# Column filters of the first four channel pairs regrouped by precision part, and the rows of squares added on GpSimd ahead of one product

## The diff under test

For the first four column steps of an image, `column_start` does all the high products of the eight channels, then waits for the low parts of x1, then does the eight low products; it begins when the last high part is there (`x1_last`) and no longer waits for `x1_lo` first. For the squares, GpSimd folds the eight rows of `acc` in three adds, of 256, 128 and 64 columns, each waiting for the one before (`acc_rows`); TensorE waits for the third, and sums the squares with one product in place of eight. The steps 4 to 15 are as they were.

```diff
@@ -206,7 +206,7 @@
 
         names = """weights_in stats_in consts_in bst_done pads setup_chain bias_image bias_hi bias_rest bias_lo bias_rows chunk_norm chunk_hi chunk_lo
             a_chain groups pow0 att1 logits expd
-            conv_done x1_lo sq_done acc_done x1_last x1_sum sums_done group_sums m0_diag g_chain pow1 scale_row
+            conv_done x1_lo sq_done acc_done acc_rows x1_last x1_sum sums_done group_sums m0_diag g_chain pow1 scale_row
             shift_sums s1_done t_hi t_lo s2_done z_hi z_lo m1_done r_full r_hi r_lo m2_full m2_done y2_hi y_hi y_lo
             rp_full rp_hi rp_lo tl_done i1_done i_hi i_lo f_done o_ready""".split()
         S = {n: ctx.enter_context(nc.semaphore(n)) for n in names}
@@ -419,6 +419,25 @@
                            skip_group_check=True)
                 i.then_inc(S["s1_done"], 1)
 
+            def column_start(b, p):
+
+
+                def out(s):
+                    return PS[:, S1_BANKS[s], 0:448].rearrange("p (n c q) -> p n c q", c=2, q=2)
+                for s in range(4):
+                    for j in range(2):
+                        ch = s * 2 + (p * PC + j)
+                        mm(out(s)[:, :, j, :], x1_channel(0, ch), k["colf"][:, 0:224], start=(j == 0), stop=False,
+                           skip_group_check=True)
+                        mm(out(s)[:, 56:112, j, :], x1_channel(0, ch), k["colf"][:, 224:336], start=False, stop=False,
+                           skip_group_check=True)
+                pe.wait_ge(S["x1_lo"], (b + 1) * NCONV)
+                for s in range(4):
+                    for j in range(2):
+                        i = mm(out(s)[:, :, j, :], x1_channel(1, s * 2 + (p * PC + j)), k["colf"][:, 0:224], start=False,
+                               stop=(j == 1), skip_group_check=True)
+                    i.then_inc(S["s1_done"], 1)
+
             def row_step(u, g, used=None, banks=Z_BANKS, lo_wait=None):
 
                 if used is not None:
@@ -661,17 +680,14 @@
                 straight(4, NCONV, conv)
                 pe.wait_ge(S["m0_diag"], b + 1)
                 mm(PS[:, 5, 0:C], ones32[0:C, :], m0d[:], start=True, stop=True)
-                pe.wait_ge(S["x1_lo"], (b + 1) * NCONV)
+                pe.wait_ge(S["x1_last"], b + 1)
                 pe.wait_ge(S["x1_sum"], (b + 1) * NCONV - 1)
-                for s in range(4):
-                    column_step(u0, 0, s, S1_BANKS[s], 0)
+                column_start(b, 0)
                 column_step(u0, 0, 4, S1_BANKS[0], 4)
-                pe.wait_ge(S["acc_done"], (b + 1) * NCONV)
+                pe.wait_ge(S["acc_rows"], (b + 1) * 3)
                 mm(PS[0:C, 1, 0:1], acc_sum[:], ones32[:, 0:1], start=True, stop=True, skip_group_check=True)
-                for r in range(ROWS):
-                    i = mm(PS[0:C, 1, 1:2], acc[:, r * C:(r + 1) * C], ones32[:, 0:1], start=(r == 0), stop=(r == ROWS - 1),
-                           skip_group_check=True)
-                i.then_inc(S["sums_done"], 1)
+                mm(PS[0:C, 1, 1:2], acc[:, 0:C], ones32[:, 0:1], start=True, stop=True,
+                   skip_group_check=True).then_inc(S["sums_done"], 1)
                 for s in range(5, 8):
                     column_step(u0, 0, s, S1_BANKS[s % 4], 4)
                 pe.wait_ge(S["g_chain"], b * G_LINKS + G_SUMS)
@@ -1300,6 +1316,12 @@
                 conv(b, 0, 0, True)
                 conv(b, 1, 1)
                 pairs(2, NCONV, lambda kk, o, t: conv(b, kk, o))
+                pool.wait_ge(S["acc_done"], (b + 1) * NCONV)
+                for n, rows in enumerate((4, 2, 1)):
+                    if n:
+                        pool.wait_ge(S["acc_rows"], b * 3 + n)
+                    v.tensor_tensor(acc[:, 0:rows * C], acc[:, 0:rows * C], acc[:, rows * C:2 * rows * C], ALU.add)\
+                        .then_inc(S["acc_rows"], 1)
                 power("pow1", "g_chain", b * G_LINKS + G_POW, gcol[:, 3, :], gcol[:, 2, :],
                       k["half"][:].to_broadcast([128, UNITS]))
                 mixing(b * UNITS, 0, lambda: power("pow0", "a_chain", (b + 1) * A_LINKS + A_VARIANCE, RS, VAR, k["half"][:]))
```

## What the kernel has to compute

```python
x = x + conv_dynamic(_gn(x))        # x: (16, 64, 112, 112); 3x3, four experts mixed per image
x = x + wavelet_mixing(_gn(x))      # _gn: 32 groups of two channels

def _gn(v, G=32, eps=1e-5):
    g = v.reshape(B_, G, C_ // G, H_, W_)
    m = mean(g, axis=(2, 3, 4)); s = var(g, axis=(2, 3, 4))
    return (g - m) / sqrt(s + eps)

def wavelet_mixing(x):              # filters along W and H (h0 low, h1 high)
    yl, yh = _dtcwt_fwd(x)          # then two small complex layers on the six bands
    ...
    return _dtcwt_inv(yl, yh2)
```

## Baseline

| | |
|---|---|
| time, median of 3 runs | 3763.84 us (3762.21 to 3767.58) |
| the profiled execution | 3767.89 us, span 3766.1 us |
| TensorE, VectorE busy | 3462.6 us (92%), 2649.3 us (70%) |
| ScalarE, GpSimd busy | 2044.6 us (54%), 1569.9 us (42%) |
| mean granted TensorE clock | 0.986 of full speed |

### Profiler output for the unedited kernel

How to read it: one execution, slowest core, us unless ns; L and a number is a source line. 1 busy time by engine, 2 the same in 40 slices (tenths; PEclk the granted TensorE clock), 3 DMA queues, 4 the chain that set the end, 5 groups by cost and what they waited for, 6 DMA issues and landing times.

```text
span 3766.1 us, 142835 instructions
## 1 busy us (share of the span) xinstructions
PE 3462.6 (92%) x59253; PEld 3035.1 (81%) x59253; DVE 2649.3 (70%) x4421; ACT 2044.6 (54%) x3740; POOL 1569.9 (42%) x1420
## 2 busy tenths in 40 slices
PE   3999998989999999999999999999898999999998
PEld 3788887878878789787888878888788887878877
DVE  4776767767677676777767677676776767767676
ACT  2564646546365563655636556464664646546365
POOL 3443434344343443435435344343434434344343
PEclk9999999999999999999999999999999999999999
DMA  6033231322314123231332303323042231422314
GB/s 140 22 93 76 69 89 28 95 60 69 96 33 95 47 69 100 50 90 31 78 91 66 79 26 88 81 69 83 22 97 70 69 90 30 97 54 69 96 41 98
DMA packets 330612, 267.83 MB, mean 71 GB/s; under 512 B 266080, under 2 KB 297712, under 8 KB 329968
## 3 DMA queue, kind: packets, MB, share of 16 engines
q1 hardware_dynamic: 329968, 258.61, 28.1%
HBM read 123.54 MB, written 51.38 MB: 46 GB/s over the span
## 4 chain that ended last, share of the span: by engine, by line
issue 32%; PE 31%; POOL 22%; SPq 7%; DVE 3%; ACT 2%; DMA 1%; POOLq 1%; DVEq 0%; ACTq 0%
POOL R L1231 13%; PE PS L395 10%; PE PS L401 7%; POOL TL L1250 5%; PE PS L514 4%; POOL RP L1241 4%; SPq L293 3%; SPq L285 3%; PE PS L537 3%; PE PS L500 2%; PE PS L509 1%; DMA xc<-in_x 1%; SPq L307 1%; ACT zr L741 1%; DVE R L851 1%
## 5 line engine op out<-in xcount | busy, mean ns | idle before, releaser
L1231 POOL TENSOR_TENSOR R<-zr,R 128x672 f16<-128x672 f32 x416 | 607.7, 1461 | 646.9 <-DVE R L1022 646.9
L741 ACT ACTIVATE zr<-PS,b1s 128x448 f32<-128x448 f32 (+1 forms) x896 | 435.9, 538 | 269.8 <-POOL R L1231 213.7
L395 PE MATMUL PS<-w,xs 128*128 128x192 f16 (+2 forms) x6750 | 500.6, 234 | 65.7 <-DVE bank_sum L1004 47.6
L1235 POOL TENSOR_TENSOR xring<-xc,xring 128x896 f16<-128x896 f32 x112 | 205.8, 1837 | 802.4 <-ACT xring L773 802.4
L395 PEld LDWEIGHTS PS<-w,xs 128*128 128x128 f16 x6750 | 481.9, 100 | 71.8 <-DVE bank_sum L1004 51.6
L1015 DVE SCALAR_TENSOR_TENSOR zr<-PS,scol,zr 128x672 f16<-128x672 f32 x448 | 408.3, 914 | 161.7 <-ACT zr L733 160.6
L453 PE MATMUL PS<-zr,m1w 64*128 64x336 f16 x5376 | 473.1, 308 | 19.7 <-ACT zr L741 17.8
L477 PEld LDWEIGHTS PS<-m2w,R 128*128 128x128 f16 x5376 | 308.0, 99 | 199.0 <-issue 107.1
L477 PE MATMUL PS<-m2w,R 128*128 128x128 f16 x5376 | 401.3, 222 | 70.7 <-POOL R L1231 38.0
L851 DVE TENSOR_TENSOR Y<-PS,Y 128x512 f16<-128x512 f32 (+1 forms) x896 | 456.3, 550 | 9.8 <-ACT Y L749 9.8
L716 ACT CAST x<-PS 112x512 f16<-112x512 f32 x224 | 131.4, 586 | 602.2 <-PE PS L401 602.2
(11 more groups left out here) (133 smaller groups left out, 7848.1 us busy)
## 6 DMA issues: line engine op xcount, KB each, us to landing
xc<-in_x SPq DMA_DIRECT2D x452, 224.0 KB, 3.6
xs<-xring SPq DMA_DIRECT2D x476, 114.0 KB, 3.3
out<-O SPq DMA_DIRECT2D x256, 196.0 KB, 2.6
xp<-xring SPq DMA_DIRECT2D x476, 57.0 KB, 2.5
zr<-in_cw SPq DMA_DIRECT2D x17, 864.0 KB, 4.5
Y<-in_x SPq DMA_DIRECT2D x14, 224.0 KB, 5.5
cw_last<-in_cw SPq DMA_DIRECT2D x1, 288.0 KB, 3.0
xc<-in_m1raw SPq DMA_DIRECT2D x1, 256.0 KB, 2.8
```

What stands on the lines that cost most here:

```text
L395: mm(PS[:, 6 + slot, lo * C:(hi + 1) * C], xsw[:, bass.ds((kk * ROWS + row) * WP + dx, LW)], w16[:, w0:w0 + (hi - lo + 1) * C], start=(row ...
L741: ins = nc.scalar.activation(rt[:, :, :, :].rearrange("p (j q) b i -> p q j (b i)", j=JG)[:, :, :, c0:c1], PS[:, 2:4, 0:JG * RW].rearrange ...
L1231: v.tensor_tensor(bands(slot, 1), rt[:, :, :, :], bands(slot, 0), ALU.subtract).then_inc(S["r_lo"], 1)
```

## Forecast, written ahead of the run

The path was taken to run through TensorE's sums into ScalarE's and VectorE's conversions. TensorE's saved 0.94 us goes into waiting for GpSimd: +0.14 us an image, +2 us over sixteen, so 3766 us, within 3758 to 3774.

## Measured

The edit cost 0.83% of the run time.

The changed kernel takes 3796.99 us (median of 4 runs, 3794.15 to 3799.66), the kernel before 3765.71 us in the same comparison: a ratio of 1.0083, with a 95% interval of 1.0066 to 1.0101, or 31.3 us and 2.0 us an image. No change was forecast.

The account below looks back on a forecast made before the run.

Parts of the forecast that it names:

- The earlier high products bring nothing: First four column steps: high products start some 0.7 us sooner, but first result comes 0.1 us later and step 4 waits as before.
- whatever moves the start of step 5 moves the rest of the image by as much: Behind the sums: ScalarE and VectorE idle 1.20 and 0.94 us until step 5's result, so its start shifts the image one to one.
- the sum of 2 us: Whole kernel: step 5 starting 0.14 us later in each image adds 2 us over sixteen images.
- What is saved on the products of squares is spent waiting for GpSimd: At the sums: TensorE saves 0.94 us but waits for GpSimd's adds (1.57 us, hand-overs about 0.2); step 5 at 809.45, not 809.31.
- the worst case that was priced: GpSimd's adds: 0.2 us more for each hand-over would give about 3775 us; no separate chance given.
- the rival to the other side: GpSimd's hand-overs nearly free, short adds cheaper: folded row at 808.75, step 5 0.2 us sooner, 3760.5 us; no separate chance given.

## Looking back

### Why the prediction was wrong

**The main cause is the clock of TensorE, and the regrouping of the first four column steps brings it down.** In twelve of the sixteen images of the changed kernel the granted clock falls to 0.50 (1.2 of 2.4 GHz) at the group sums or just behind them, for 6.7 us in the fourth image, and the time from the first operation on the sums to the end of VectorE's chain grows from 11.5 to between 13.7 and 15.1 us. These excesses add up to 32 us; the kernel got 31.3 us slower. With the regrouping alone the kernel took 3796.8 us against 3769.8 before (ratio 1.0080), with GpSimd's adds and the single product alone 3774.0 (1.0011), without a fall there.

Point by point; a column step filters two channels, with high products on the high fp16 part of the first layer's result and low products on the rest:

- *The step that failed is "The earlier high products bring nothing": the regrouping was put at no cost because VectorE starts its first conversion no sooner.* The times behind it held. VectorE starts that conversion at 812.50 in the fourth image, which is 806.84 after taking off the shift of 5.66 us, against 806.85 before, and the first four results come 0.14 us later. But TensorE starts the four steps some 0.7 us sooner and still cannot begin step 4 before VectorE allows it, so that its idle time moves: 0.4 us before the four steps and 1.05 us behind them, in place of 1.1 and 0.3. These two gaps have the same sum as before and another place, next to step 4 and the sums. The regrouping alone cost 27 us of the 31, and the falls of the clock in that kernel account for 26.
- *With it failed "whatever moves the start of step 5 moves the rest of the image by as much", and the sum of 2 us.* It prices an image by its path at a fixed clock. Step 5 moved by 0.12 us, and the kernel lost 2.0 us an image, since steps 5 and later ran at half clock: 43 products in 6.7 us and not 64. Taken by itself the sentence also says too much: with seven of the eight products of squares left out of the kernel before, step 5 came 0.8 us sooner, VectorE's chain ended as much sooner, and the kernel gained 8 us, where it would be 13 over sixteen images.
- *What is saved on the products of squares is spent waiting for GpSimd, +0.14 us an image.* That held. The three adds took 1.67 us with their hand-overs, where 1.57 and 0.2 were estimated, TensorE waited 0.87 us, and step 5 starts 0.12 us later. With GpSimd's adds and the single product alone, the images grow by 1.9 us together up to the end of VectorE's chain; the kernel was 4 us slower, and the other 2 us were not followed. With eight wide products put before step 4 or into the wait for GpSimd, which keeps the rest of the change, the clock does not fall there and the kernel is at 1.0006 and 1.0007 of the one before, with intervals that reach from 0.9996 to 1.0016. The forecast 2 us are 1.0005.
- *The range ended at 3774 us*, and the worst case that was priced, 0.2 us more for each hand-over, at about 3775, just outside it. Neither it nor the rival to the other side held an idle TensorE that has a price of its own.

What makes the clock fall was narrowed down by what TensorE does between its first four steps and step 5. Idle time summed over the stretch doesn't tell: with GpSimd's adds and the single product alone TensorE is idle for 2.3 us of 6.3 and the clock stays up, with the regrouping alone it is idle for 1.45 of 6.3 and the clock falls. The order of the products doesn't either, since eight products of 224 columns added to the changed kernel in the gap before step 4 leave no fall (3766.3 us against 3762.1 before). Nor does that gap by itself: with the same eight products behind step 4 instead, and the gap as long as ever, the clock stays up as well (3765.6 us). Six one-column products in that second place left the falls (3799.5 us against 3769.8 before). So, as far as these runs show, the gap before step 4 and the stretch of waiting or one-column products behind it act together. The Trainium skill, "TensorE: Matmul & The Clock Gate", section "A second HAM failure mode: psum-queue depth-cycling", tells of a kernel whose TensorE "micro-idles between MM groups frequently enough" for the clock to go up and down; the trace agrees, with no gap over 1.05 us between the last bank and the fall, though as many gaps of the same sum, with GpSimd's adds and the single product alone, brought no fall. The same page, section "What's actually happening", names two states of this clock, half and full rate; here the stretches show 0.50 and 1.00.

Open are three things. Why four images of sixteen keep their clock with the same gaps was not tried. The two kernels with wide products ran on another chip than the four other experiments, and the changed kernel was not run beside them; that it would have fallen there too is not shown, and what is said of the order, of the single gap and of wide products hangs on it. The part of the regrouping and the time that the falls take don't. And of the 13 us gained by the left out products, 7 are lost again between the end of VectorE's chain and the next image's last bank; which wait does that was not followed.

### What to carry to other kernels

When a change moves idle time of TensorE, ask not only whether it lies on the path, but what lies next to it: with the column steps regrouped and nothing else changed, a gap that moved beside products of one column cost 27 us here at an unchanged sum of idle time (1.45 us of the stretch from the last bank to the sums). Compare the granted clock stretch by stretch before looking for a longer wait, since at half clock it is the next stage, not the one with the gap, that shows the loss. An earlier start is no gain where the consumer is not free. Where such a gap can't be avoided, spare wide products in it are worth a try: with them the clock stayed up and the kernel took 0.06% more than before.

### What the runs showed of the hardware

- Gaps of 0.39, 1.05 and 0.87 us, with products between them, were followed by a clock of 0.50 for 6.7 us in the fourth image of the changed kernel, and by a fall in twelve of its sixteen images; gaps of 1.12, 0.33 and 0.86 us (GpSimd's adds and the single product alone) were not, in any of sixteen images.
- Six fp32 products of one column (twelve passes, 0.86 us of TensorE counted as busy) behind step 4 did not keep the clock up: it fell in eleven images. With eight fp16 products of 224 columns (0.93 us) in the same place, on another chip, it fell there in none. So a wait that the busy time shows as filled need not be filled for the clock.
- A fall cost less than half of its length. Where the clock stood at half for 6.7 us the way to the end of VectorE's chain took 2.1 to 2.6 us longer, and where it did so for 10 us (the third image, and three others) 3.4 to 3.6. At full clock TensorE is busy for 5.84 us of 6.7 in that stage with 64 products, and at half clock for all 6.7 with 43.
